# A language-model tower on one core: queries turned by transposing DMAs instead of TensorE, keys in one PSUM bank, and a root of their own for the queries

### Which function is being tuned?

```python
# T = 2048 tokens, C = 256, H = 16 heads, D = 64
h = concat(token_table[x], cat_table[x])
z = layernorm(h)
q = (z @ Wq).reshape(B, T, H, D); k = (z @ Wk).reshape(B, T, H, D); v = (z @ Wv).reshape(B, T, H, D)
q = q * rsqrt(mean(q * q, axis=-1) + eps) * q_rms_w
k = k * rsqrt(mean(k * k, axis=-1) + eps) * k_rms_w
gate = softplus(einsum('bthd,hd->bht', k, u_n) / sqrt(D))
scores = q k^T / sqrt(D) - dist * omega_eff * gate[key]   # causal
h = h + softmax(scores) @ v @ Wproj
h = h + coupling_network(layernorm(h))
```

### What was edited?

Queries: TensorE's transposes and ScalarE's evictions are gone; SyncE issues one transposing DMA per tile from QT into STQ (turn_q). Keys: TensorE turns both halves through the one bank TB, the first half of tile t in step t+1 and the second in step t+2, and VectorE evicts both in step t+2. VectorE scales the queries right after their sums, with a root and a reciprocal of their own, and the keys later with another pair. SyncE stores queries and keys of two tiles right after the odd tile is turned. The declarations of the semaphores are left out of the diff.

```diff
...
@@ -503,17 +503,21 @@
             e.wait_ge(w_split, 6)
             e.dma_start(wp, wproj.rearrange("(a p) n -> p a n", p=P)).then_inc(ld_wp, 16)
 
-            def store(t, r, n):
-                staged = r == 0 and t > 0
-                if staged:
-                    stage_q(n - 1)
+            def store(t, r):
                 e.wait_ge(v_copied, t + 1)
                 e.dma_start(v_d[P * t:P * (t + 1), :], VS[:, r, :]).then_inc(v_stored[r], 16)
-                if staged:
-                    stage_k(n - 1)
+
+            def turn_q(t, r, n):
+
+                e.wait_ge(q_high, t + 1)
+                e.wait_ge(q_low, t + 1)
+                if r == 0:
+                    at_least(e, q_stored, n * 16)
+                e.dma_start_transpose(STQ[:, :, P * r:P * (r + 1)], QT[:, r, :, :].rearrange("p h d -> p (h d)")).then_inc(stq_filled[r], 16)
 
             def stage_q(n):
-                e.wait_ge(stq_filled, n * 4 + 4)
+                for r in range(2):
+                    e.wait_ge(stq_filled[r], 16 * (n + 1))
                 e.dma_start(qT_d[:, :, bass.ds(n * (2 * P), 2 * P)].rearrange("h r t -> r h t"), STQ[:, :, :]).then_inc(q_stored, 16)
 
             def stage_k(n):
@@ -554,7 +558,12 @@
                         e.dma_start(B1[MAX_ROW:MAX_ROW + 1, hd, chunk(b)], mrow[at:at + TPB, :]).then_inc(mrow_in, 16)
 
             for t in range(NT - 1):
-                store(t, t % 2, t // 2)
+                r, n = t % 2, t // 2
+                store(t, r)
+                turn_q(t, r, n)
+                if r == 1:
+                    stage_q(n)
+                    stage_k(n)
             ahead, behind = slice(0, AHEAD), slice(AHEAD, T)
             e.wait_ge(rows_set, 6)
             e.wait_ge(rows_zeroed, 2)
@@ -567,11 +576,13 @@
             e.dma_start(c_d[:, ahead], CT[:, ahead]).then_inc(c_stored, 16)
             e.wait_ge(c_stored, 16)
             rows_of(0, 0, ahead, ld_a1_ahead)
-            store(NT - 1, (NT - 1) % 2, (NT - 1) // 2)
+            store(NT - 1, 1)
             e.wait_ge(v_done, NT)
             for r in range(2):
                 e.wait_ge(v_stored[r], 16 * (NA // 2))
             for c in range(NA // TPB):
+                if c == NA // TPB - 1:
+                    turn_q(NT - 1, 1, NT // 2 - 1)
                 load_b(0, c)
                 load_kv(0, c)
             stage_q(NT // 2 - 1)
@@ -921,55 +932,45 @@
                     a.activation(ls[:, 1, :], mv[:, 1, 1:2], ACT.Sqrt, bias=eps_t[:, 0:1]).then_inc(ln_sqrt, 1)
                     normed(1, 1)
 
-            def evac_q(t, r, n, k):
-
-                e.wait_ge(trq_done, t * 2 + k + 1)
-                if k == 0 and r == 0:
-                    at_least(e, q_stored, n * 16)
-                a.activation(STQ[:, 8 * k:8 * k + 8, P * r:P * (r + 1)],
-                             bank((TB, TA)[k]).bitcast(F16).rearrange("p (h n) -> p h n", n=P), ACT.Copy).then_inc(stq_filled, 1)
-
             def keys_high(t, r):
                 e.wait_ge(kw_ready, t + 1)
+                at_least(e, stk_filled, 2 * (t - 1))
                 a.activation(KT[:, r, :, 0:D], KW[:, :, :], ACT.Copy).then_inc(k_high, 1)
 
             def step(t, r, n):
                 first, last = t == 0, t == NT - 1
                 near_end = t >= NT - 2
-                n_before = n - 1 if r == 0 else n
-                if not first:
-                    keys_high(t - 1, 1 - r)
                 e.wait_ge(q_done, t + 1)
                 at_least(e, redq_done, t)
                 a.activation(SQ[:, 0:H, :].rearrange("p h d -> p (h d)"), QB.rearrange("p a n -> p (a n)"), ACT.Square).then_inc(sqq_ready, 1)
+                if not first:
+                    keys_high(t - 1, 1 - r)
+                e.wait_ge(redq_done, t + 1)
+                a.activation(sr[:, 0:H], ms[:, 0:H], ACT.Sqrt, bias=eps_t[:, 0:1], scale=1.0 / D).then_inc(srq_ready, 1)
                 e.wait_ge(k_done, t + 1)
                 at_least(e, redk_done, t)
                 a.activation(SQ[:, H:, :].rearrange("p h d -> p (h d)"), KB.rearrange("p a n -> p (a n)"), ACT.Square).then_inc(sqk_ready, 1)
                 if last:
-                    rows_out(0, TB, slice(0, P * 8))
+                    rows_out(0, 4, slice(0, P * 8))
                     rows_out(1, 5, slice(P * 8, AHEAD))
                 if not last:
                     e.wait_ge(xt_done, t + 2)
                     a.activation(XH[:, 1 - r, :, :].rearrange("p a n -> p (a n)"), bank(TA)[:, C:2 * C], ACT.Copy).then_inc(xh_ready, 1)
-                if not first:
-                    evac_q(t - 1, 1 - r, n_before, 0)
+                e.wait_ge(qn_ready, t + 1)
+                at_least(e, stq_filled[r], 16 * n)
+                a.activation(QT[:, r, :, D:P], QN[:, :, :], ACT.Copy).then_inc(q_high, 1)
                 e.wait_ge(redk_done, t + 1)
-                a.activation(sr[:, :], ms[:, :], ACT.Sqrt, bias=eps_t[:, 0:1], scale=1.0 / D).then_inc(sr_ready, 1)
+                a.activation(sr[:, H:], ms[:, H:], ACT.Sqrt, bias=eps_t[:, 0:1], scale=1.0 / D).then_inc(srk_ready, 1)
+                if t == 1:
+                    e.wait_ge(ld_wp, 16)
+                    a.activation(wph[:, :, :], wp, ACT.Copy).then_inc(wph_ready, 1)
+                e.wait_ge(v_done, t + 1)
+                at_least(e, v_stored[r], n * 16)
+                a.activation(VS[:, r, :], VB.rearrange("p a n -> p (a n)"), ACT.Copy).then_inc(v_copied, 1)
                 if not near_end:
                     e.wait_ge(bn_ready, t + 3)
                     a.activation(ls[:, r, :], mv[:, r, 1:2], ACT.Sqrt, bias=eps_t[:, 0:1]).then_inc(ln_sqrt, 1)
-                if not first:
-                    evac_q(t - 1, 1 - r, n_before, 1)
-                e.wait_ge(qn_ready, t + 1)
-                a.activation(QT[:, r, :, D:P], QN[:, :, :], ACT.Copy).then_inc(q_high, 1)
-                if t == 1:
-                    e.wait_ge(ld_wp, 16)
-                    a.activation(wph[:, :, :], wp, ACT.Copy).then_inc(wph_ready, 1)
-                if not near_end:
                     normed(t + 2, r)
-                e.wait_ge(v_done, t + 1)
-                at_least(e, v_stored[r], n * 16)
-                a.activation(VS[:, r, :], VB.rearrange("p a n -> p (a n)"), ACT.Copy).then_inc(v_copied, 1)
                 if t == NA:
                     softplus(0)
 
@@ -989,8 +990,6 @@
 
             tiles(step)
             keys_high(NT - 1, 1)
-            evac_q(NT - 1, 1, NT // 2 - 1, 0)
-            evac_q(NT - 1, 1, NT // 2 - 1, 1)
             softplus(1)
             rows_out(2, TA, slice(AHEAD, T))
 
@@ -1202,23 +1201,14 @@
                 for _ in range(n):
                     pe.matmul(dst, w[:, 0:P], w, start=True, stop=True)
 
-            def transposes(src, r, k, done):
-
-                for h in range(8):
-                    last = pe.transpose(bank((TB, TA)[k]).bitcast(F16)[:, P * h:P * (h + 1)], src[:, r, 8 * k + h, :], ident16[:, :])
-                last.then_inc(done, 1)
-
-            def first_queries(t, r):
-                e.wait_ge(q_high, t + 1)
-                e.wait_ge(q_low, t + 1)
-                transposes(QT, r, 0, trq_done)
-
-            def keys(t, r):
+            def keys(t, r, k):
+
                 e.wait_ge(k_high, t + 1)
                 e.wait_ge(k_low, t + 1)
-                for k in range(2):
-                    e.wait_ge(stq_filled, t * 2 + k + 1)
-                    transposes(KT, r, k, trk_done)
+                at_least(e, stk_filled, 2 * t + k)
+                for h in range(8):
+                    last = pe.transpose(bank(TB).bitcast(F16)[:, P * h:P * (h + 1)], KT[:, r, 8 * k + h, :], ident16[:, :])
+                last.then_inc(trk_done, 1)
 
             def key_rows(ts, tb):
 
@@ -1239,17 +1229,18 @@
                     e.wait_ge(w_split, 4)
                 at_least(e, kn_ready, t)
                 project(KB, 1, r, (0, 1)).then_inc(k_done, 1)
+                if t >= 2:
+                    keys(t - 2, r, 1)
                 if last_t:
                     e.wait_ge(cp_ready, 1)
-                    e.wait_ge(stk_filled, t * 2 - 2)
-                    key_rows(range(0, 8), TB)
                     e.wait_ge(v_copied, t)
+                    key_rows(range(0, 8), 4)
                     key_rows(range(8, NA), 5)
                 if first:
                     e.wait_ge(w_split, 6)
                     project(VB, 2, r, (0, 1)).then_inc(v_done, 1)
                     e.wait_ge(w_split, 7)
-                at_least(e, stk_filled, t * 2 - 2)
+                at_least(e, g_read, t)
                 for k, (half, xs, n) in enumerate(((0, XH, 2), (1, XH, 2), (0, XL, 1), (1, XL, 1))):
                     last = pe.matmul(bank(TA)[:, 0:n * H], xs[:, r, half, :], wg[:, half, 0:n, :].rearrange("p n h -> p (n h)"), start=k == 0, stop=k == 3)
                 last.then_inc(g_done, 1)
@@ -1259,17 +1250,11 @@
                     e.wait_ge(idx_ready, 1)
                     keep_busy(bank(TB), wh[:, 0, 0, 0:512], 15)
```

(86 more changed lines are left out.)

### What did one profiled run look like?

How to read it: one execution, slowest core, us unless ns; L and a number is a source line. 1 busy time by engine, 2 the same in 40 slices (tenths; PEclk the granted TensorE clock), 3 DMA queues, 4 the chain that set the end, 5 groups by cost and what they waited for, 6 DMA issues and landing times.

```text
span 1009.0 us, 21306 instructions
## 1 busy us (share of the span) xinstructions
PE 952.7 (94%) x7730; PEld 608.3 (60%) x7730; DVE 856.8 (85%) x1693; ACT 709.9 (70%) x1192; POOL 693.3 (69%) x598
## 2 busy tenths in 40 slices
PE   4899999968999999999999999999999999999996
PEld 2778777744565565555555555555456554797664
DVE  6788888888899799799799799899889978784776
ACT  4577777754677676776776776767677777687894
POOL 5888897653975975975876877786687598422343
PEclk8999999998999999999999999999999999999998
DMA  5244445495014113202402401402401200100002
GB/s 170 79 157 136 136 139 159 155 259 147 17 43 122 29 44 94 56 22 72 99 22 64 107 23 43 113 17 64 112 18 44 79 1 2 25 1 1 1 1 84
DMA packets 89872, 74.63 MB, mean 74 GB/s; under 512 B 7320, under 2 KB 85128, under 8 KB 89768
## 3 DMA queue, kind: packets, MB, share of 16 engines
q1 hardware_dynamic: 87655, 69.07, 24.2%
q0 software_dynamic: 1536, 2.11, 0.8%
q10 hardware_dynamic: 576, 2.10, 0.6%
HBM read 46.64 MB, written 27.61 MB: 74 GB/s over the span
## 4 chain that ended last, share of the span: by engine, by line
PE 61%; POOL 14%; issue 13%; DVE 7%; ACT 2%; DMA 2%; SPq 1%; POOLq 0%; DVEq 0%; ACTq 0%
PE PS L1308 18%; PE PS L1289 10%; PE PS L1344 9%; PE PS L1349 9%; PE PS L1435 4%; PE PS L1410 3%; POOL accl L820 2%; POOL KT L775 2%; DVE mxp L1653 2%; POOL acc L481 2%; PE PS L1321 2%; PE PS L1421 2%; POOL E L667 1%; POOL E L661 1%; PE PS L1347 1%
## 5 line engine op out<-in xcount | busy, mean ns | idle before, releaser
L1047 ACT ACTIVATE PB<-PS,bts 128x512 f32<-128x512 f32 (+3 forms) x640 | 381.7, 621 | 145.7 <-PE PS L1349 134.3
L481 POOL TENSOR_TENSOR acc<-acc,PB 128x512 f32<-128x512 f32 (+3 forms) x304 | 357.6, 1188 | 78.7 <-ACT PB L1047 64.6
L1653 DVE TENSOR_REDUCE mxp<-PS 128x1 f32<-128x512 f32 x384 | 255.8, 683 | 58.6 <-PE PS L1289 58.4
L1308 PE MATMUL PS<-PB,V 128*64 128x512 f32 (+3 forms) x1280 | 293.9, 529 | 0.0
L1289 PE MATMUL PS<-A,BM 128*64 128x512 f16 (+3 forms) x1280 | 236.8, 355 | 8.4 <-DMA A<-c_d 3.5
L1344 PE MATMUL PS<-B,A 128*64 128x512 f16 (+3 forms) x1280 | 239.1, 348 | 1.5 <-DVE mxp L1653 1.2
L1349 PE MATMUL PS<-B,A 128*64 128x512 f16 (+3 forms) x1280 | 238.9, 348 | 0.0
L481 DVE TENSOR_TENSOR acc<-acc,PB 128x512 f32<-128x512 f32 (+1 forms) x208 | 181.4, 872 | 3.9 <-ACT PB L1047 3.2
L1344 PEld LDWEIGHTS PS<-B,A 128*64 128x64 f16 x1280 | 87.8, 110 | 79.9 <-issue 49.3
L1650 DVE CUSTOM_DVE_ANT_0 PS<-PS,mask_m 128x128 f32<-128x128 f32 (+3 forms) x256 | 124.1, 494 | 6.1 <-PE PS L1289 5.7
L1349 PEld LDWEIGHTS PS<-B,A 128*64 128x64 f16 x1280 | 87.1, 110 | 58.6 <-issue 33.4
(11 more groups left out here) (229 smaller groups left out, 1462.8 us busy)
## 6 DMA issues: line engine op xcount, KB each, us to landing
v_d<-VS SPq DMA_DIRECT2D x16, 512.0 KB, 3.2
qT_d<-STQ SPq DMA_DIRECT2D x8, 1024.0 KB, 5.7
kT_d<-STK SPq DMA_DIRECT2D x8, 1024.0 KB
B<-qT_d SPq DMA_DIRECT2D x32, 256.0 KB, 4.0
A<-kT_d SPq DMA_DIRECT2D x32, 256.0 KB, 2.8
V<-v_d SPq DMA_DIRECT2D x32, 256.0 KB, 3.4
BM<-qT_d SPq DMA_DIRECT2D x32, 128.0 KB, 4.8
B<-qT_d SPq DMA_DIRECT2D x32, 128.0 KB, 3.7
```

What stands on the lines that cost most here:

```text
L481: eng.tensor_tensor(dst, dst, src, ALU.add).then_inc(added(iv, k, hd)[0], 1)
L1047: a.activation(PB[:, unit % P_RING, c0:], s_bank(unit)[:, c0:], ACT.Exp, bias=bts[:, par, hd, s_:s_ + 1], scale=0.125).then_inc(exp_done, 1)
L1308: last = pe.matmul(o_bank(b)[rows, c0:], V[:, j, rows], PB[:, (2 * k + hd) % P_RING, c0:], start=j == 0, stop=j == block_tiles(b) - 1)
L1653: v.tensor_reduce(to, src, AX.X, ALU.max).then_inc(mx_read, 1)
```

### How long did it take before?

| | before |
|---|---|
| median of 3 runs | 1011.28 us (1010.04 to 1012.39) |
| profiled execution, its own time | 1010.7 us |
| its span | 1009.0 us |
| busy: TensorE, VectorE, ScalarE, GpSimd | 952.7, 856.8, 709.9, 693.3 us |
| loop over tiles | from about 35 to 213 us of the span |
| store of two tiles of turned queries, 1 MB, issue to landing | 5.7 us |
| store of a tile of values, 0.5 MB, issue to landing | 3.2 us |

### What happened to the run time?

New time over old: 1.0166, so slower.

The changed kernel takes 1027.97 us (1027.24 to 1028.67), the kernel before 1011.28 us: a ratio of 1.0166, 95% interval 1.0153 to 1.0178, or 16.7 us slower. Both times are medians of four executions. 1018 us were forecast. The profiled execution has a span of 1026.0 us against 1009.0.

A forecast was written before the change was run, and what follows sets the result against it. VectorE was taken to set the loop's pace, with the larger loss in SyncE's queue behind the loop. 1011.3 + 1.5 (loop) + 5.5 (behind it) gave about 1018 us, range 1002 to 1045.

The forecast's parts named there:

- the term for the queue behind the loop: Behind the tile loop: key store near 206, 3 MB at 280 GB/s, rows near 219 instead of 213; 5 to 6 us.
- the sum: Whole kernel: 1011.3 us before, plus 1.5 for the loop and 5.5 behind it, about 1018 us.
- The loop: Token-tile loop: VectorE sets the pace at about 11.5 us per tile; near 1 or 2 us lost over fourteen tiles.
- The transposing DMAs: Tile loop, 0.5 MB per tile: 1.8 us each, which fit; over 6 us each, DMA sets the pace, possibly past 1050.
- The strongest way to the other side: Root and store hidden, VectorE at 10.4 us per tile: 13 us gained, 5 lost behind, 1003 us; faster given 0.25.

### Why was the prediction wrong?

The direction and the place were right: slower, by a late store of keys at the end of the tile loop. The size was wrong, 6.7 us forecast and 16.7 measured, and the time of 1028 us lay inside a range, 1002 to 1045, that was wide enough to hold very different outcomes.

**The main cause.** In the changed kernel the keys of a tile are evicted one tile later, so SyncE, which works its list in order, can issue the store of tiles 12 and 13 only at 209.8 us instead of 199.9, and with it all that stands behind it: a store of values, a new transposing DMA of 0.5 MB, and then the loads that the first maxima need. The bias rows that TensorE needs for them were asked for at 224.8 instead of 211.2, and the maxima started 13.5 us later (227.1 for 213.6), while the tile loop itself ended 0.9 us earlier. With only SyncE's order changed so that the work for the maxima went ahead of the late key store, the values and the transposing DMA, the excess over the kernel before fell from 1.66% to 0.93%; with only that transposing DMA moved back it stayed at 1.56%, which can't be told from 1.66%. The kernel before, with nothing but that store held back by 4.9 us, became 0.35% slower. The second part is volume: behind the loop the queue then carries a key store of 1 MB and two transposing DMAs of 0.5 MB more. With the order mended and the two last transposing DMAs cut to an eighth, 0.93% fell to 0.49%; a part of this may be TensorE's clock, which was 0.85 instead of 0.75 in the stretch of the maxima. The last 0.49% was not taken apart further. So the order of the queue is shown for somewhat under half of the excess, the volume for about a quarter at most.

**The step that failed: the term for the queue behind the loop.** The prediction put the key store near 206 us, let 3 MB pass at 280 GB/s in 11 us, had the rows arrive near 219 instead of 213, and charged 5.5 us. Measured, the maxima started 13.5 us later, and 3.5 us more were lost behind their start, for which the sum had no term:

- The store went out at 209.8. Its eviction stands behind the last tile's query root, which stands on ScalarE behind the key copy, which waits for GpSimd (the key product ran from 202.7 to 205.1). This is read from the chain of the trace; no run moved GpSimd's work. With the key store split in two, which removed VectorE's own wait for it, it still went out at 208.9.
- From there to the rows' load it took 15.0 us, and 2.2 more until they had landed, and not 11 in all. The chain is partly serial: the transposing DMA held SyncE for 5.03 us, and only after the next loads could the rows' store go out (220.46), land (4.30 us) and release the load. The mean rate in the gap was 213 GB/s, not 280.
- Nothing was charged behind that. The stretch of the maxima took 23.2 us for 20.7: TensorE's mean granted clock was 0.65 there against 0.84 before (1 is 2.4 GHz, 0.5 is 1.2), after it had stood idle for 14.7 us (twelve small matmuls took 1.49 us instead of 0.85), and VectorE had three key evictions among the maxima instead of two, 0.7 us more. In the kernel before with its store held back these twelve matmuls took 1.49 us as well and the evictions were two: its stretch took 21.8 us. So about 1 us of the 2.5 comes without any of the change's own work; the rest was not taken apart. What follows the maxima took 1.0 us more.

**The loop: right in kind, its sum off.** The prediction had TensorE relieved by 1.2 us a tile (its busy time fell by 0.8 to 0.9) and VectorE setting the pace at 11.5 us, by a root with nothing to hide it and a wait for the key store every second tile. The idle time before the queries' reciprocal is 0.38 us in most tiles and that before the eviction 1.4 us in a pair, so both waits were there. The pace was 11.9 us, not 11.5 (and 11.4 in the kernel before, not 11.3). The missing part is the query subtraction, which took 3.24 us for 2.46, since it now starts right behind the key scaling and ends only when GpSimd's product has. Before, 1.2 us of key evictions stood in between. Worked out from its own paces, 11.5 against 11.3 over fourteen tiles, the loss would have been 2.8 us and not the 1.5 of the sum. Measured, the loop ended 0.9 us earlier, because the first tiles and the last two, of which the sum took no account, were shorter. The first three query subtractions start 11.0 and 10.2 us apart against 13.0 and 11.3 before, the last four 12.2, 10.8 and 10.3 against 12.1, 10.3 and 13.1. That the loop cost nothing was not foreseen, and it hid a part of the error behind it.

**The transposing DMAs: they fit, but not at the price given.** The prediction counted 1.8 us each, like plain bytes at 280 GB/s. They took 4.4 to 8.4 us from issue to landing, 6.7 in the median. It also said that above 6 us each DMA would set the pace and the time could pass 1050: they were above 6, and this did not come, as they moved beside the other work of the loop. That a price over three times too low did no harm to the argument on the loop was luck. Plain copies of the same bytes take nearly as long (5.7 in the median) and give the same time for the kernel (1.62% slower for 1.66%). The Trainium skill, "Advanced Engine Details and Errata", section "X-Bar Transpose (TRN2)", says that such transposes are as fast as regular DMAs: these runs agree, for copies in packets of 256 bytes (4.4 us for 4.2 and 4.5 where each moved almost alone). Its figure of 350 to 400 GB/s is not reached here; the slices of the trace in which only such a DMA moves show some 205 to 225 GB/s.

**The strongest way to the other side** asked for a root and a store that the new order hides. Neither was hidden. Splitting the store removed its wait and gained only about 3 us of 17: ScalarE then waited for the transposing DMA instead (12.6 us between 50 and 200 us of the span, for 3.9).

### What carries over to other kernels?

Ask of a change that makes one transfer later what stands behind it in the same queue, and follow that list up to the first instruction that another engine waits for: here 5 us of lateness cost 3.3 us, and 10 us of it with 1 MB more cost 17. Work off the issuing engine's list entry by entry, with a time for each issue, each landing that the next one waits for, and the rate of small packets; a total of bytes over the best rate gave 11 us for what took 17. Where two engines alternate on the same kind of instruction, note what stood between them before it is moved.

### What did the runs show of the hardware?

- VectorE's subtraction of two SBUF operands (1024 columns) takes 1.22 us when it is first, and ends about 1.08 us behind a GpSimd product that was under way before it: 2.46 us when it started 1.03 us after the product, 3.24 when it started 0.25 after it. When the subtraction started first, by 0.07 us, it took its 1.22 us and GpSimd's product 3.35 instead of 2.41. The Trainium skill, "SBUF — State Buffer", section "Who interferes with whom", says that a VectorE instruction with two SBUF inputs contends with a GpSimd instruction that reads SBUF, and that issue order decides who blocks. The trace agrees in both orders. The key copies out of PSUM that stood in this place before were not slowed (1.28 us for two).
- How long an issue held SyncE depended on its kind and on what was ahead. A store of 0.5 MB held it for 0.32 us in most tiles of the kernel before, and for 1.86 us right behind the issue of a 1 MB store. A transposing DMA of 0.5 MB held it for 2.2 us with no transfer under way and for up to 5.9 us behind others, 4.2 in the median; a plain copy of the same bytes for 0.64 in the median. Plain loads behind such copies stood for 4.14 and 6.51 us.
- The store of values that is issued 0.4 us behind the 1 MB key store landed after 6.8 to 7.4 us in the changed kernel, and the one issued between the two transposing DMAs after 3.3 to 3.5 us; the median in the kernel before is 3.2. It was the store ahead of it, and not the transposing DMAs, that made it late.
